# Swin blocks taken by quads of four areas, with scores as tiles of 32 rows and 256 columns

**Trace summary.** The page is one execution under the profiler, slowest core; times in us unless marked ns, Lnnn a source line. Parts: engine busy times, 40 slices in busy tenths (PEclk is TensorE's granted clock), DMA queues, the critical chain, the costliest instruction groups (busy, mean ns, idle before and its releaser), DMA issues. The chain is left out here.

```text
span 6489.7 us, 111795 instructions
## 1 busy us (share of the span) xinstructions
PE 5961.9 (92%) x40608; PEld 2413.4 (37%) x40608; DVE 4737.1 (73%) x7803; ACT 3996.4 (62%) x4861; POOL 2413.5 (37%) x2260
## 2 busy tenths in 40 slices
PE   7999999999999789999999799999997999999576
PEld 2222222222222222222222255555553545555355
DVE  6666666666666379999999677777775777777577
ACT  4777777777777557777777544544443444444465
POOL 2566665666656511112211133333342333333100
PEclk9999999999999989999999899999998999999787
DMA  1010110101100121111110000000001111110233
GB/s 38 16 25 15 32 25 14 27 13 32 25 7 17 24 46 36 36 36 36 30 31 19 19 13 15 16 16 15 18 11 25 17 18 16 16 18 15 70 105 101
DMA packets 214466, 179.54 MB, mean 28 GB/s; under 512 B 175712, under 2 KB 178528, under 8 KB 204704
## 3 DMA queue, kind: packets, MB, share of 16 engines
q1 hardware_dynamic: 213920, 172.23, 11.7%
HBM read 112.78 MB, written 47.71 MB: 25 GB/s over the span
## 5 line engine op out<-in xcount | busy, mean ns | idle before, releaser
L214 POOL TENSOR_TENSOR a_sum_p<-a_sum_p,a_p 128x512 f32<-128x512 f32 x960 | 1231.7, 1283 | 732.7 <-ACT a_p L265 730.7
L265 ACT ACTIVATE a_p<-a_s_ps 128x1024 f32<-128x1024 f32 x1024 | 1042.2, 1018 | 435.1 <-PE a_s_ps L460 429.6
L714 DVE TENSOR_SCALAR_CACHE_REDUCE a_p<-a_s_ps 128x1024 f32<-128x1024 f32 x1024 | 1212.7, 1222 | 68.0 <-PE a_s_ps L778 38.4
L680 ACT ACTIVATE a_p<-a_p,a_nrow 128x4096 f32<-128x4096 f32 x256 | 949.7, 3710 | 411.6 <-DVE a_nrow L717 411.6
L473 PE MATMUL a_acc<-a_p,a_vt 128*64 128x512 f32 x4096 | 1104.2, 617 | 0.6 <-ACT a_accs L251 0.6
L790 PE MATMUL a_acc<-a_p,a_vs 128*64 128x512 f32 x4096 | 999.0, 609 | 1.1 <-ACT a_res L687 1.1
L345 DVE TENSOR_SCALAR_CACHE_REDUCE a_srow<-a_s_ps 128x1024 f32<-128x1024 f32 x512 | 626.3, 1223 | 345.8 <-PE a_s_ps L448 345.0
L1052 ACT ACTIVATE w_p<-w_s 128x512 f32<-128x512 f32 x512 | 322.4, 630 | 870.1 <-DVE w_s L1134 868.5
L355 DVE TENSOR_REDUCE a_mparts<-a_s_ps 128x1 f32<-128x1024 f32 x512 | 626.1, 1223 | 239.0 <-PE a_s_ps L448 239.0
L1012 POOL TENSOR_TENSOR w_kb<-w_k,w_hmask 128x512 f32<-128x512 f32 x512 | 565.2, 1120 | 479.7 <-PE w_s_ps L1251 319.6
L1000 POOL TENSOR_TENSOR w_rstd<-w_var,w_minus_half 128x8 f32<-128x8 f32 x160 | 261.4, 1634 | 1070.9 <-ACT w_var L1033 1070.9
(11 more groups left out here) (169 smaller groups left out, 7559.0 us busy)
## 6 DMA issues: line engine op xcount, KB each, us to landing
bl_s<-bl_drow SPq DMA_DIRECT2D x8, 2048.0 KB, 7.3
a_xa<-x SPq DMA_DIRECT2D x8, 1024.0 KB, 7.3
a_xr<-x SPq DMA_DIRECT2D x16, 512.0 KB, 6.8
a_rden<-a_rrow SPq DMA_DIRECT2D x64, 128.0 KB, 2.9
after_attention<-a_res SPq DMA_DIRECT2D x64, 128.0 KB, 2.4
a_xa<-after_attention SPq DMA_DIRECT2D x8, 1024.0 KB, 7.5
a_xr<-after_attention SPq DMA_DIRECT2D x16, 512.0 KB, 8.5
a_qs<-a_packed SPq DMA_DIRECT2D x32, 256.0 KB, 4.6
```

The costliest lines, as they stand in the source:

```text
L214: e.tensor_tensor(sum_p[:, y], sum_p[:, y], p[:, kt % NP, CH:UQ], ALU.add).then_inc(addp_done, 1)
L265: e.activation(p[:, kt % NP], s_ps[:, slot_b(kt)].rearrange("p a n -> p (a n)"), ACT.Exp).then_inc(exp_done, 1)
L680: e.activation(p[:, s], p[:, s], ACT.Exp, bias=nrow[:, s:s + 1], accum_out=z[:, s:s + 1]).then_inc(exp_done, 1)
L714: e.tensor_scalar(p[:, s, c * PW:c * PW + PW], s_ps[:, c % 2].rearrange("p a n -> p (a n)"), 1.0, None, ALU.mult, ALU.max, accum_out=nm[:, ...
```

**Old kernel.**

- time, median of 3 runs: 6515.67 us (6513.88 to 6518.07)
- profiled execution, its own time: 6491.53 us
- its span: 6489.7 us
- TensorE matmul busy: 5961.9 us (92%)
- VectorE busy: 4737.1 us (73%)
- ScalarE busy: 3996.4 us (62%)
- GpSimd busy: 2413.5 us (37%)
- granted TensorE clock, mean: 0.963

**Task.**

```python
WS, SHIFT, NH, C = 8, 4, 8, 64
HD = C // NH
def _block(x, H, W, shift, mask, n1g, n1b, qw, qb, pw, pb, rpb, n2g, n2b, f1w, f1b, f2w, f2b):
    h = layernorm(x, n1g, n1b)
    ...
    xw = ...                                   # areas of 8x8 tokens: (B_, N = 64, C)
    q, k, v = (qkv[0] * SCALE, qkv[1], qkv[2]) # (B_, 8 heads, 64, 8)
    attn = jnp.einsum('bhnd,bhmd->bhnm', q, k) + bias[None]   # + mask, if shifted
    attn = jax.nn.softmax(attn, axis=-1)
    o = jnp.einsum('bhnm,bhmd->bhnd', attn, v).transpose(0, 2, 1, 3).reshape(B_, N, Cc)
    o = o @ pw + pb
    ...
    x = shortcut + o.reshape(B, L, Cc)
    h2 = layernorm(x, n2g, n2b)
    return x + (jax.nn.gelu(h2 @ f1w + f1b, approximate=False) @ f2w + f2b)
```

**Modification.** A step is now a quad, two pairs of areas. The scores of an area are two matmuls of 32 rows and 256 columns (four heads each) for each half, into two PSUM banks; the keys are spread over four heads only, so kb is half as large. Bias, maxima, subtraction and exponential are one instruction each over 1024 columns, in place in `p`. A quad's scores fill both banks of `s_ps`, its turned scores both of `pt_ps`, and `pt` has one buffer of that size. An iteration has four steps, the pieces of A, C and F are placed anew between them on each engine, and the hardware loops are gone: all 32 chunks are written out.

```diff
+        hmask4 = sb("hmask4", [128, 4])
-        kb = sb("kb", [128, 4, NH, WT])
-        s1 = sb("s1", [128, 2, NH, WT])
-        nmx = sb("nmx", [128, 2, NH])
-        s2 = sb("s2", [128, 2, NH, WT])
-        p = sb("p", [128, 2, NH * WT])
-        pt = sb("pt", [128, 2, 4, 128])
+        kb = sb("kb", [128, 2, 2, 4, WT])
+        p = sb("p", [128, 2, 2 * CH])
+        nmx = sb("nmx", [128, 2, 16])
+        pt = sb("pt", [128, 2, 2, 2, 128])
...
+        def steps():
+            chunk = lambda m: m if 0 <= m < NCHUNK else None
+            for it in range(-1, NCHUNK + 2):
+                for u in range(NQ):
+                    yield it, u, chunk(it + 1), chunk(it - 1), chunk(it - 2)
...
+            def keys(n):                                     # GpSimd
+                m = n // NQ
+                if n % NQ == 0:
+                    e.wait_ge(qk_done, m * 2 + 1)
+                if n >= 2:
+                    e.wait_ge(s_done, n - 1)
+                w0 = n % NQ * 2
+                e.tensor_tensor(kb[:, n % 2], k[:, m % 2, w0:w0 + 2].unsqueeze(2).broadcast_to([128, 2, 4, WT]),
+                                hmask4[:].unsqueeze(1).unsqueeze(3).broadcast_to([128, 2, 4, WT]), ALU.mult)\
+                    .then_inc(kb_done, 1)
...
+            def exponentials(n):                             # ScalarE
+                e.wait_ge(soft_done, n * 3 + 3)
+                e.activation(p[:, n % 2], p[:, n % 2], ACT.Exp).then_inc(e_done, 1)
+            def transposed(n):
+                e.wait_ge(tp_done, n + 1)
+                if n:
+                    e.wait_ge(pv_done, n)
+                e.activation(pt[:].rearrange("p g r a n -> p (g r a n)"), pt_ps[:].rearrange("p g n -> p (g n)"), ACT.Copy)\
+                    .then_inc(pt_done, 1)
...
-            def scores(it, i, b):
-                e.wait_ge(kb_done, it * NW + (i + 1))
-                if third(it, i):
-                    e.wait_ge(soft_done, it * (3 * NW) + (3 * i - 5))
-                own_wait(e)
+            def scores(n):                                   # TensorE
+                m = n // NQ
+                e.wait_ge(kb_done, n + 1)
+                if n:
+                    e.wait_ge(soft_done, (n - 1) * 3 + 1)
+                if n % NQ == 0:
+                    e.wait_ge(qk_done, m * 2 + 2)
+                for r in range(2):
+                    for h in range(2):
+                        for hg in range(2):
+                            rows = slice(64 * h + 32 * hg, 64 * h + 32 * hg + 32)
+                            ins = e.matmul(s_ps[64 * h:64 * h + 64, hg, r * 256:r * 256 + 256], q[rows, m % 2, n % NQ * 2 + r],
+                                           kb[rows, n % 2, r].rearrange("p i m -> p (i m)"), start=True, stop=True)
+                ins.then_inc(s_done, 1)
...
+            for it, u, a, c, f in steps():                   # TensorE's order
+                n = it * NQ + u
+                has_a, has_c = a is not None, c is not None
+                if u == 0 and has_a and LA == 2:
+                    first_mean(a)
+                if quad(n + 1):
+                    scores(n + 1)
+                if u == 1 and has_c:
+                    projection(c)
+                if u == 1 and has_a:
+                    if LA == 2:
+                        second_mean(a)
+                    else:
+                        first_mean(a)
+                if u == 2 and has_a:
+                    spread(0, a * LA + LA - 1)
+                if u == 3 and has_a:
+                    values(a)
+                if quad(n - 1):
+                    products(n - 1)
+                if u == 0 and has_a and LA == 2:
+                    square_sums(0, a * LA)
+                if u == 1 and has_c:
+                    third_mean(c)
+                if u == 2 and has_c:
+                    square_sums(1, c)
+                if u == 0 and f is not None:
+                    second_layer(f)
+                if u == 1 and has_a:
+                    square_sums(0, a * LA + LA - 1)
+                if u == 2 and has_a:
+                    query_key(a)
+                if quad(n):
+                    transposes(n)
+                if u == 0 and has_a and LA == 2:
+                    spread(0, a * LA)
+                if u == 0 and has_c:
+                    turn_o(c)
+                if u == 2 and has_c:
+                    spread(1, c)
+                if u == 3 and has_c:
+                    hidden(c)
```

More of the change, by code:

```diff
@@ L838, in _swin @@
     NW = 8
+    NQ = 4
     NH, HD, WT = 8, 8, 64
@@ L923, in _swin, with quad @@
         XD = 4 if shifted else 2
[L924 to L946, removed]
+        CONSTS = 5 + 2 * NV
+        def steps():
[3 more added lines that the diff above has]
+                    yield it, u, chunk(it + 1), chunk(it - 1), chunk(it - 2)
+        def quad(n):
+            return 0 <= n < NQUAD
         @block.sync
@@ L962, in pieces @@
                     r0 = c * 8 + h * 32 + (SHIFT if shifted else 0)
-                    rows = dram[bass.ds(im, 1), :, r0:r0 + 8].rearrange("a c r w -> (a c) r w")
+                    rows = dram[im, :, r0:r0 + 8]
                     if not shifted:
@@ L980, in _ @@
                 load(0, c)
-            with e.Fori(0, NI - 1) as im:
+            for im in range(NI):
                 for c in range(NC):
-                    e.wait_ge(x2_done, im * NC + (c + 1))
-                    load(im + 1, c)
+                    if im < NI - 1:
+                        e.wait_ge(x2_done, im * NC + c + 1)
+                        load(im + 1, c)
                     store(im, c)
-            for c in range(NC):
-                store(NI - 1, c)
             for b in range(2):
-                e.wait_ge(stored[b], NCHUNK // 2 * (16 * XD) + 1)
+                e.wait_ge(stored[b], NCHUNK // 2 * 16 * XD)
         @block.gpsimd
@@ L1001, in power @@
                     .then_inc(rs_done[st], 1)
[L1003 to L1020, removed]
+            def keys(n):
[10 more added lines that the diff above has]
+                n = it * NQ + u
+                if u == 2 and c is not None:
+                    power(1, c)
+                if quad(n + 2):
+                    keys(n + 2)
+                if u == 0 and a is not None and LA == 2:
+                    power(0, a * LA)
+                if u == 1 and a is not None:
+                    power(0, a * LA + LA - 1)
         @block.scalar
         def _(e):
-            e.sem_inc(e_done, 2)
             e.wait_ge(w_loaded, NLOAD)
@@ L1034, in variance, with scaled @@
                              ACT.Copy, bias=EPS).then_inc(norms_done[st], 1)
-            def scaled(st, n, which, c):
+            def scaled(st, n, which, m):
                 e.wait_ge(normv_done[st], n * 2 + 2)
@@ L1054, in transposed @@
[L1054 to L1094, removed]
@@ L1137, in outputs @@
[L1137 to L1143, removed]
+                e.tensor_tensor(p[:, n % 2].rearrange("p (h m) -> p h m", m=WT), p[:, n % 2].rearrange("p (h m) -> p h m", m=WT),
+                                nmx[:, n % 2].unsqueeze(2).broadcast_to([128, 16, WT]), ALU.add).then_inc(soft_done, 1)
+            def outputs(n):
+                b = n % NQ
+                e.wait_ge(pv_done, n + 1)
+                if b == 0 and n:
+                    e.wait_ge(ot_ps, n // NQ)
@@ new lines, in key_query, with values @@
+            def key_query(a):
+                e.wait_ge(qk_ps, a * 2 + 1)
+                e.tensor_scalar(k[:, a % 2].rearrange("p w n -> p (w n)"), lin_a[:, 0], col("k_b"), None, ALU.add)\
+                    .then_inc(qk_done, 1)
+                e.wait_ge(qk_ps, a * 2 + 2)
+                e.tensor_scalar(q[:, a % 2].rearrange("p w n -> p (w n)"), lin_a[:, 1], col("q_b"), SCALE, ALU.add, ALU.mult)\
+                    .then_inc(qk_done, 1)
+            def values(a):
+                for h in range(2):
+                    e.wait_ge(v_ps, a * 2 + h + 1)
+                    for par in range(2):
+                        r = slice(64 * par, 64 * par + 64)
+                        e.tensor_tensor(
+                            v[r, a % 2, h, :, :, par, 0:HD],
+                            lin_a[r, 1 - h].rearrange("p (w a b d) -> p w a b d", w=NW, b=2, d=HD)[:, :, :, par],
+                            vb[r].rearrange("p (a b d) -> p a b d", b=2, d=HD)[:, :, par].unsqueeze(1)
+                            .broadcast_to([64, NW, 4, HD]), ALU.add).then_inc(v_done, 1)
@@ new lines, in _ @@
+            for it, u, a, c, f in steps():
+                n = it * NQ + u
+                has_a, has_c = a is not None, c is not None
+                if u == 0 and has_a and LA == 2:
+                    e.wait_ge(x_loaded[a % NC], (a // NC + 1) * 16 * XD)
+                    centre(0, a * LA, x[:, a % NC])
+                if quad(n + 1):
+                    add_bias(n + 1)
+                if u == 1 and has_c:
+                    residual(c)
+                if u == 1 and has_a:
```

(112 more changed lines are left out.)

234 lines of the change are left out of this document (50 added, 184 removed).

**Forecast.** The prediction took TensorE's order of work in the two Swin blocks as the bound. Scores save at most 274 us over 256 quads; three quarters of that, 205 us, gives 6310 us, range 6220 to 6420.

**Outcome.** The edit saved 3.4% of the run time.

The changed kernel takes 6295.67 us (median of 4 runs, 6290.16 to 6296.73) beside 6514.77 us of the kernel before (4 runs): a ratio of 0.9663, 95% interval 0.9647 to 0.968, about 219 us less. The profiled execution took 6290.16 us.

A forecast was written before the change was run, and what follows sets the result against it.

The forecast's parts named there:

- TensorE's order of work sets the pace: Both Swin blocks: TensorE busy 977.34 of 1040.00 and 963.07 of 1050.00 us, some 36 us a chunk; only its time counts.
- four 32-row tiles run side by side and a quad's scores cost 1.07 us instead of 2.14: Scores on TensorE, 16 passes of 256 columns: saves 1.07 us for each of 256 quads, 274 us at most.
- everything else on TensorE costs the same because its columns stay: Transposes, products, norms and MLP on TensorE keep their columns, so no saving was forecast from them.
- the new order puts a group or two between a result and its use, so that a quarter of the gain is lost, 69 us: TensorE order in the Swin blocks: the shorter order mostly holds; three quarters of 274 us, 205 us, is kept.
- single buffers could expose exponentials or copies, 0.6 us in each quad (the way to slower): Score and transpose buffers: tiles take turns, nothing saved, 256 x 0.6 = 154 us exposed, 6670 us; slower given 0.09.
- the longer passes save up to 130 us on VectorE, which is not the limit: Softmax passes of 1024 columns, with halved GpSimd key spreading: up to 130 us off VectorE, only about 75% busy.

**Why the time came out near the prediction, and which steps of it did not hold.**

The measured 6295.67 us lie in the forecast range (6220 to 6420 us), 14 us from the forecast 6310 us. That it came so near is partly luck. The forecast took at most 274 us off TensorE's work, all of it in the scores, and kept three quarters of it, 205 us. In fact about 365 us went, and only about 60% of it was kept, 219 us: two steps missed, in opposite directions.

The main cause of the outcome: TensorE, which sets the pace of both Swin blocks, had 6.0 and 5.4 us less work a chunk at full clock (33.8 to 27.8 us in the first block, 30.6 to 25.2 us in the second), 365 us over 64 chunks. Some 215 us of it come of the scores' smaller tiles, and at least some 108 us of longer groups of the same kind of matmul, with fewer changes between them. Of the 365 us, 147 us went back into TensorE's idle time and into time at half clock. A chunk's attention is now taken in four quads (a quad is two pairs of areas) instead of eight pairs.

- *That TensorE's order of work sets the pace*: held. It was busy 94% and 92% of the time in the blocks. With each softmax pass of the changed kernel split in two again, which gives VectorE and ScalarE more to do and TensorE the same, the kernel became only 0.3% slower (ratio to the kernel before 0.9697 after 0.9663).
- *That four 32-row tiles run side by side and a quad's scores cost 1.07 us instead of 2.14*: held. The matmuls take 1.09 us, and from their start to the next group's start 1.02 us, where those of two pairs took 2 x 1.01 us: 1.00 us for each of 256 quads, 256 us of the 274. With the changed kernel's scores made as 64-row tiles over 512 columns again, the same number of columns in half as many instructions, they take 1.93 us (1.86 from start to start), 0.84 us a quad or 215 us for the tiles alone; by the table TensorE's work rises by 3.8 and 3.4 us a chunk. The Trainium skill (TensorE: Matmul & The Clock Gate, "Part 3: Packing small matmuls") says that tiles in different row groups run together and gives a speedup of 3.07 for four; the trace here agrees that they run together, with 1.93 us for 8 instructions of 512 columns against 1.09 us for 16 of 256, and no run here has one tile at a time to compare with 3.07.
- *That everything else on TensorE costs the same because its columns stay*: missed; the forecast put this term at nothing. Between the kernel before and the changed kernel with its score tiles undone, the score tiles are alike, and still the work falls by 2.2 and 2.0 us a chunk. A quad has one group each of scores, turns (transposes) and products where two pairs had two, so a chunk has 12 changes of group fewer. From start to the next group's start, a pair's turns take 0.59 us and a quad's 1.02, a pair's products 0.57 and a quad's 1.04, two pairs' scores 2 x 1.01 and a quad's of the same tiles 1.86: together 0.42 us a quad, 1.7 us a chunk, 108 us in all. Cutting the groups of turns and products in two again, in the kernel with the later GELU told of below (7 and 6 more changes a chunk), raised the work by 0.9 and 1.2 us, 0.13 to 0.2 us each, which would make 1.6 to 2.4 us for 12. So most of these 2 us are the changes of group, shown from both sides. Some 40 us of the 365 are in neither the tiles' 215 nor these 108 us and stay open; that the code of the new kernel also lacks the separate waits of the old was not tested by itself.
- *That the new order puts a group or two between a result and its use, so that a quarter of the gain is lost, 69 us*: this is the step that was mis-sized; 147 us were lost, 40% of what was gained. The deduction had nothing for the clock. In each chunk of the first block the exponential, a table load of 1.28 us and the GELU stand ahead of the next chunk's squares on ScalarE; TensorE waits 2.1 us for them and then runs at 0.50 of its clock for some 6 us. In the second block it waits 2.7 us for the GELU. With the first block's GELU placed behind those squares and the second MLP matmul behind the turns, the kernel takes 6190.57 us, 1.7% less again, and the first block's chunks 30.7 instead of 34.2 us.
- *That single buffers could expose exponentials or copies, 0.6 us in each quad (the way to slower)*: not seen. In the two stretches of the changed kernel TensorE waits for the squares, the GELU and the inverse root of a variance, and for no exponential or copy.
- *The loops*: not in the sum. The kernel before with its hardware loops written out took 0.5% less (ratio 0.9949, interval 0.9929 to 0.9969). A wait of about 3.5 us at each image is gone from its trace, but in its profiled execution the first block's chunks are no shorter (37.39 after 36.81 us), so this cause is likely and not shown.
- *That the longer passes save up to 130 us on VectorE, which is not the limit*: VectorE's busy time fell by 176 us (4737.1 to 4560.6), and it is indeed not the limit.

What follows is that the parts of this change do not add up. The score tiles by themselves are worth 0.9% in the kernel before (ratio 0.9911) and 0.6% in the changed one (0.9722 after 0.9663), though they take 3 to 4 us of work from every chunk of about 35 in either. Taken as times alone, these two results say that the tiles hardly matter, as if the scores were hidden behind something else; the rows of TensorE say that their work went and was handed back. Reading the 219 us as "the tiles" or as "the longer groups" would both be wrong: what each is worth depends on how much of it idle time and half clock take back. The new placing of the norms and the MLP was not run apart from the quads, so its own share stays open.

**What to carry to other kernels.**

Split the time of an iteration on the bounding engine into idle, lost to half clock and work before and after a change; a change that takes work away can look weak, and undoing it can look cheap, while the work is really gone and waits to be collected by a better order. Count the changes between kinds of matmul, 0.1 to 0.2 us each here, as well as the columns. On ScalarE, keep a table load with its pair of activations away from a small operation that TensorE needs next: moving it (and one matmul on TensorE with it) gave some 105 us here, nearly half of what the whole change gave.

**What the runs showed of the hardware that was not expected.**

The granted clock of TensorE went down when the 32-row tiles took work off it. Undoing the tiles, with the same order, raised it in each pair of kernels that differ by this: 0.90 to 0.94 and 0.95 to 0.99 in the changed kernel, 0.98 to 1.00 and 0.95 to 1.00 in the one with the later GELU; doing them in the kernel before lowered it from 0.98 to 0.97 and from 0.97 to 0.89. Less work is not the rule behind it: the groups of turns and products cut in two, in the kernel with the later GELU, raised the work by about 1 us a chunk, and the clock still fell from 0.98 and 0.95 to 0.90 in both blocks.

A wait just ahead is not the whole reason. In that kernel with its groups cut, the same matmuls behind the same wait of 0.34 us ran at full clock in one chunk and at half clock in another, as two pieces of its TensorE timeline show:

```profile
3867.07 1.08 PE L1325 MATMUL w_lin_c<-w_g,w_w 128*64 128x512 f32 x4 [0.34 <-ACT w_g L1038]
...
4104.62 1.98 PE L1325 MATMUL w_lin_c<-w_g,w_w 128*64 128x512 f32 x4 [0.34 <-ACT w_g L1038]
```

In the first piece the four matmuls take 1.08 us and in the second 1.98 us. Its first chunks in the first block took 31.1 us and nearly all later ones 34.1 us, and in the second block they alternate between 30.5 and 34.3 us: the order of work is the same and the clock is not. The kernel with the later GELU and 64-row tiles had a mean of 1.00 in the second block with 1.9 us idle in each chunk. What exactly makes the clock fall was not settled by these runs.
